# Expert tiles of a mixture-of-experts stage: a four-tile hardware loop replaced by 72 tiles written out

## The chip, the cores and the metric

The kernel runs on one core of one Trainium2 chip. The metric is the device time in microseconds of one launch. Three runs of the kernel before gave 3253.64, 3254.18 and 3255.38, so the median is 3254.18 us. One further execution was profiled: it took 3254.9 us, and the trace spans 3253.2 us from its first to its last instruction. Times inside the trace are microseconds from the start of that span.

## What is computed

Two post-layernorm transformer layers over 16 x 512 = 8192 tokens of width 128. The part that matters here is the feed-forward of the first layer, a mixture of 8 experts with the two best per token:

```python
logits = x @ router_w.T + router_b
topv, topi = top_k(logits, 2)
gates = softmax(topv)
for e in range(8):
    w = sum(gates * (topi == e))
    h = silu(x @ gate_w[e].T) * (x @ up_w[e].T)      # 128 -> 512
    out += (h @ down_w[e].T) * w                     # 512 -> 128
```

Before it come an attention of 4 heads and a layernorm, behind it a layernorm, an attention of 16 heads with rotary positions and a distance bias, a layernorm, a feed-forward with values rounded to a 4-bit grid, and a last layernorm.

## The kernel before, in words

The phases run one after the other, each in a block of its own that ends in a barrier of all engines. `moe_phase` routes the tokens, copies each token's row to two places of a buffer in HBM (`moe_rows`, sorted by expert and padded so that a tile of 256 slots has one expert; POOL's scatter, line 809), and then works through NJ = 72 tiles of 256 rows. Which expert a tile has is known only at run time: TensorE reads it from the table `moe_expert_of` into a register (`expert(j)`, line 902), and the register then takes part in the address of each expert weight.

For one tile the work is, in this order:
- SP loads 256 rows into `moe_in` (line 853).
- TensorE turns them with two transposes into `moe_rT_ps` (`turn`, line 874). ScalarE writes the rounded half (line 926), VectorE the remainder (line 967).
- `hide` is 24 matmuls of 256 columns (lines 93 to 95: every product is made of three f16 passes) in two halves, `hf` = 0 and 1, each with a gate and an up part. ScalarE applies silu (line 933), VectorE multiplies (line 974), ScalarE rounds (line 939), POOL forms the remainder `moe_h_lo` (line 863).
- `result` is 24 matmuls of 128 columns (lines 895 to 897) that need both halves of `moe_h_lo`. ScalarE copies the sum (line 945) and issues the store (line 947).

TensorE's order is written out by hand with a lead of two tiles. Its step j is: read the expert of j+1, `turn(j + 2)`, `hide(j + 1)`, `result(j)`. Every buffer exists twice, chosen by r = j % 2.

The steps of every engine are run by a helper `tiles` (line 836). It writes out steps 0 and 1, then a hardware loop (`Fori`, line 843) of 17 iterations with four steps each for 2 to 69, then steps 70 and 71. Each of the five engines has its own loop with its own counter. The step numbers inside the loop are registers, so the values that its waits compare with are computed at run time too (lines 38, 871 and 889). At a step with `opens` set TensorE reads two experts, its own and the next one's; at the others it reads only the next one's and takes its own from the register of the step before:

```python
def step(j, r, opens):
    e = expert(j) if opens else loaded_expert[0]
    if has(j, 1, NJ):
        e_next = loaded_expert[0] = expert(j + 1)
```

`opens` is set at steps 0, 1, 70 and 71 and at the first of the four steps in the loop.

Of the kernel before, what the change touches and what calls it, by code (L numbers as in the profile page):

```python
# [34 lines left out]
def wait(eng, sem, value):  # L35

    if not isinstance(value, int) or value > 0:
        eng.wait_ge(sem, value)
# [557 lines left out]
def expert_tiles(n_tokens, n_experts):  # L596

    most = (2 * n_tokens + n_experts * (SLOTS - 1)) // SLOTS
    return most + most % 2

def moe_phase(nc, io, per):
# [13 lines left out]
    NJ = expert_tiles(NT * P, E)  # L616
    xs = nc.dram_tensor("moe_rows", [NJ * SLOTS, D], F32, kind="Internal").ap()
    ys = nc.dram_tensor("moe_results", [NJ * SLOTS, D], F32, kind="Internal").ap()
    with ExitStack() as ctx:
# [194 lines left out]
        with ExitStack() as part:  # L814
# [18 lines left out]
            xs_t = xs.rearrange("(j c p) d -> j p c d", c=2, p=P)  # L833
            ys_t = ys.rearrange("(j c p) d -> j p c d", c=2, p=P)

            def tiles(eng, step):

                step(0, 0, True)
                step(1, 1, True)  # L840
                fours = (NJ - 4) // 4
                if fours:
                    with eng.Fori(0, fours) as m:
                        for k in range(4):
                            step(4 * m + (2 + k), k % 2, k == 0)
                for j in range(2 + 4 * fours, NJ):
                    step(j, j % 2, True)

            @block.sync
            def _(sp):  # L850
                def step(j, r, opens):
                    wait(sp, turned, j - 1)
                    sp.dma_start(rows[:, r, :, :], xs_t[j]).then_inc(loaded[r], 16)
                tiles(sp, step)

            @block.gpsimd
            def _(pool):
                def step(j, r, opens):
                    for hf in range(2):
                        n = 2 * j + hf  # L860
                        wait(pool, y_mm, j - 1)
                        pool.wait_ge(h_hi_done, n + 1)
                        pool.tensor_tensor(h_lo[:, r, 2 * hf:2 * hf + 2, :],  # L863
                                           h32[:, hf, :].rearrange("p (c s) -> p c s", c=2),
                                           h_hi[:, r, 2 * hf:2 * hf + 2, :], ALU.subtract).then_inc(h_lo_done, 1)
                tiles(pool, step)

            @block.tensor
            def _(pe):
                def turn(j, r):  # L870
                    pe.wait_ge(loaded[r], 16 * (j // 2 + 1))
                    wait(pe, rT_lo_done, j - 1)
                    for c in range(2):
                        mm = pe.transpose(rT_ps[r][:, c * P:(c + 1) * P], rows[:, r, c, :], ident[:, :])  # L874
                    mm.then_inc(turned, 1)

                def hide(j, r, e):
                    pe.wait_ge(rT_lo_done, j + 1)
                    for hf in range(2):
                        wait(pe, h_done, 2 * j + hf - 1)  # L880
                        for m, ps in ((0, g_ps[hf]), (1, u_ps[hf])):
                            for c in range(2):
                                f = slice((2 * hf + c) * P, (2 * hf + c + 1) * P)
                                mm = three_passes(pe, ps[:, c, :], w_hi[:, m, e, f], w_lo[:, m, e, f],
                                                  rT_hi[:, r, :], rT_lo[:, r, :])
                        mm.then_inc(hidden, 1)

                def result(j, r, e):
                    pe.wait_ge(h_lo_done, 2 * j + 2)
                    wait(pe, res_done, j - 1)  # L890
                    for c in range(2):
                        s = slice(c * P, (c + 1) * P)
                        for f in range(FC):
                            n = slice(f * P, (f + 1) * P)
                            pe.matmul(y_ps[r][:, c, :], h_hi[:, r, f, s], w_hi[:, 2, e, n], start=(f == 0), stop=False)
                            pe.matmul(y_ps[r][:, c, :], h_lo[:, r, f, s], w_hi[:, 2, e, n], start=False, stop=False)
                            mm = pe.matmul(y_ps[r][:, c, :], h_hi[:, r, f, s], w_lo[:, 2, e, n], start=False,
                                           stop=(f == FC - 1))
                    mm.then_inc(y_mm, 1)

                def expert(j):
                    return pe.value_load(expert_of[0:1, bass.ds(j, 1)], min_val=0, max_val=E - 1)

                loaded_expert = [None]
# [5 lines that stand above are left out]
                    if has(j, 2, NJ):  # L910
                        turn(j + 2, r)
                    if has(j, 1, NJ):
                        hide(j + 1, 1 - r, e_next)
                    result(j, r, e)

                turn(0, 0)
                turn(1, 1)
                hide(0, 0, expert(0))
                tiles(pe, step)

            @block.scalar
            def _(act):
                def split_rows(j, r):
                    act.wait_ge(turned, j + 1)
                    wait(act, hidden, 2 * j - 2)
                    act.activation(rT_hi[:, r, :], rT_ps[r][:, :], ACT.Copy).then_inc(rT_hi_done, 1)  # L926

                def hide(j, r):
                    for hf in range(2):
                        n = 2 * j + hf  # L930
                        act.wait_ge(hidden, n + 1)
                        wait(act, h_done, n - 1)
                        act.activation(act_out[:, hf, :], g_ps[hf][:, :, :].rearrange("p c s -> p (c s)"),
                                       ACT.Silu, scale=1.0 / WS).then_inc(silu_done, 1)
                    for hf in range(2):
                        n = 2 * j + hf
                        act.wait_ge(h_done, n + 1)
                        wait(act, y_mm, j - 1)
                        act.activation(h_hi[:, r, 2 * hf:2 * hf + 2, :],  # L939
                                       h32[:, hf, :].rearrange("p (c s) -> p c s", c=2), ACT.Copy).then_inc(h_hi_done, 1)  # L940

                def result(j, r):
                    act.wait_ge(y_mm, j + 1)
                    wait(act, stored[r], 16 * (j // 2))
                    act.activation(res[:, r, :, :], y_ps[r][:, :, :], ACT.Copy, scale=1.0 / WS).then_inc(res_done, 1)
                    act.wait_ge(res_done, j + 1)
                    act.dma_start(ys_t[j], res[:, r, :, :]).then_inc(stored[r], 16)

                def step(j, r, opens):
                    if has(j, 2, NJ):  # L950
                        split_rows(j + 2, r)
                    if has(j, 1, NJ):
                        hide(j + 1, 1 - r)
                    result(j, r)

                split_rows(0, 0)
                split_rows(1, 1)
                hide(0, 0)
                tiles(act, step)
                for r in range(2):  # L960
                    act.wait_ge(stored[r], 16 * (NJ // 2))

            @block.vector
            def _(dve):
                def split_rows(j, r):
                    dve.wait_ge(rT_hi_done, j + 1)
                    dve.tensor_tensor(rT_lo[:, r, :], rT_ps[r][:, :], rT_hi[:, r, :], ALU.subtract).then_inc(rT_lo_done, 1)  # L967

                def hide(j, r):
                    for hf in range(2):  # L970
                        n = 2 * j + hf
                        dve.wait_ge(silu_done, n + 1)
                        wait(dve, h_lo_done, n - 1)
                        dve.scalar_tensor_tensor(h32[:, hf, :], u_ps[hf][:, :, :].rearrange("p c s -> p (c s)"),
                                                 1.0 / WS, act_out[:, hf, :], ALU.mult, ALU.mult).then_inc(h_done, 1)

                def step(j, r, opens):
                    if has(j, 2, NJ):
                        split_rows(j + 2, r)
                    if has(j, 1, NJ):  # L980
                        hide(j + 1, 1 - r)

                split_rows(0, 0)
                split_rows(1, 1)
                hide(0, 0)
                tiles(dve, step)
    return ys

# [1081 lines left out]
```

## Time and profile before

| what | us |
|---|---|
| median of three runs | 3254.18 |
| profiled execution, its own time | 3254.9 |
| its span | 3253.2 |
| expert tiles, first transpose to the barrier behind them | 722.8 to 1067 |
| the loop of 17 iterations on TensorE | 740.7 to 1055.3 |

The profile names PE (TensorE's matmuls), PEld (its weight loads, which overlap them), DVE (VectorE), ACT (ScalarE), POOL (GpSimd) and SP (the queue of loads). A q behind an engine's name is its instruction queue, where register arithmetic, branches and reads of a table into a register are executed. "Idle before" is the time that an engine had nothing to do ahead of an instruction, with what released it; "issue" means that the profile shows nothing that it waited for. The ends of matmuls are modelled, so the distance between two starts is the sounder measure, and it is the one used here.

### The profile page before, as it was taken

The page shows a single profiled execution, that of the slowest core. Times are in us where ns is not written, and L with a number is a line of the kernel's source. Part 1 is how long each engine was busy: PE and PEld are TensorE (multiplying, and loading weights), DVE is VectorE, ACT ScalarE, POOL GpSimd, SP SyncE. Part 2 cuts the span into 40 slices and gives each one's busy share as a digit, 9 for nine tenths or more (in the row PEclk, how much of TensorE's full clock was granted, in tenths as well). Part 3 has the DMA queues.
Part 4 walks back from the last instruction along what each step waited for, and adds up shares of the span by engine and source line. Part 5 has one row for each costly group of instructions (what it writes and reads, how often), then busy time and mean ns, then how long its engine had stood idle before and what let it go on. Part 6 is the DMA issues. An engine that isn't in the chain of part 4 may idle for free.

```text
span 3253.2 us, 64128 instructions
## 1 busy us (share of the span) xinstructions
PE 2717.2 (84%) x19037; PEld 1490.0 (46%) x19038; DVE 2122.1 (65%) x5366; ACT 1945.7 (60%) x4518; POOL 2017.8 (62%) x2001
## 2 busy tenths in 40 slices
PE   1999942019999049999999999999999999999994
PEld 1333322008888025555555555555555555555552
DVE  5799985003333536777777776776777777777772
ACT  1444422006666447777777777777777777777761
POOL 0011111764445078888888888888888888888742
PEclk8999955559999569999999999999999999999995
DMA  4000015111121112222222222222222221221110
GB/s 117 1 1 0 0 52 204 52 50 56 55 58 53 36 51 68 60 60 63 53 69 60 53 64 58 63 64 56 57 66 59 61 63 51 70 62 53 53 43 7
DMA packets 163893, 180.61 MB, mean 56 GB/s; under 512 B 38128, under 2 KB 101552, under 8 KB 162352
## 3 DMA queue, kind: packets, MB, share of 16 engines
q1 hardware_dynamic: 135856, 151.22, 16.3%
q0 software_dynamic: 8192, 16.79, 1.9%
q10 hardware_dynamic: 19584, 9.44, 1.0%
q8 instruction: 124, 2.03, 0.3%
q14 instruction: 137, 1.12, 0.1%
HBM read 74.04 MB, written 36.18 MB: 34 GB/s over the span
## 4 chain that ended last, share of the span: by engine, by line
PE 59%; POOL 3%; issue 1%; ACT 1%; DVE 1%; DMA 0%; SPq 0%; ACTq 0%; POOLq 0%; DVEq 0%
PE a_turned L1352 15%; PE a_mixed L1364 15%; PE a_score L1342 11%; PE a_work L1314 3%; PE a_work L93 2%; PE a_work L95 2%; PE a_work L94 2%; PE tl_side L1386 2%; PE tl_side L1417 1%; PE tl_side L1423 1%; PE tl_side L1379 1%; POOL tl_got L1899 0%; DMA a_qk_sw<-a_qk 0%; POOL a_qk_lo L1889 0%; POOL a_qk L1883 0%
## 5 line engine op out<-in xcount | busy, mean ns | idle before, releaser
L1615 DVE CUSTOM_DVE_ANT_0 a_score<-a_score,a_bias 128x512 f32<-128x512 f32 x1024 | 689.1, 715 | 322.5 <-PE a_score L1342 320.7
L1492 ACT ACTIVATE a_prob<-a_score,a_neg_max 128x512 f32<-128x512 f32 x1024 | 692.0, 685 | 25.8 <-DVE a_neg_max L1615 23.7
L1352 PE MATMUL a_turned<-ident,a_prob 128*128 128x128 f32 x4096 | 560.3, 280 | 0.0
L1501 ACT ACTIVATE a_pT<-a_turned 128x512 f32<-128x512 f32 x512 | 305.8, 597 | 421.8 <-PE a_turned L1352 419.3
L1364 PE MATMUL a_mixed<-a_pT,a_v 128*64 128x512 f32 x2048 | 552.0, 618 | 1.8 <-DVE a_attT L1641 1.5
L1352 PEld LDWEIGHTS a_turned<-ident,a_prob 128*128 128x128 f32 x4096 | 439.3, 141 | 217.8 <-issue 209.3
L1889 POOL TENSOR_TENSOR a_qk_lo<-a_qk,a_qk_hi 128x512 f16<-128x512 f32 x256 | 296.8, 1160 | 239.9 <-ACT a_qk_hi L1508 237.2
L1625 DVE COPY a_pT<-a_turned 128x512 f32<-128x512 f32 x512 | 350.7, 685 | 0.7 <-PE a_turned L1352 0.7
L1880 POOL TENSOR_TENSOR a_qk<-a_qk,a_cc 128x512 f32<-128x512 f32 x256 | 326.8, 1277 | 20.2 <-DMA a_qk_sw<-a_qk 19.4
L1883 POOL TENSOR_TENSOR a_qk<-a_qk,a_qk_sw 128x512 f32<-128x512 f32 x256 | 325.4, 1271 | 20.1
L1881 POOL TENSOR_TENSOR a_qk_sw<-a_qk_sw,a_ss 128x512 f32<-128x512 f32 x256 | 326.8, 1277 | 0.0
L863 POOL TENSOR_TENSOR moe_h_lo<-moe_h,moe_h_hi 128x512 f16<-128x512 f32 x144 | 163.5, 1156 | 180.6 <-ACT moe_h_hi L939 180.6
L489 POOL TENSOR_TENSOR a_piece<-a_piece 128x512 f32<-128x512 f32 x16 | 24.3, 1517 | 380.1 <-ACT a_piece L401 380.1
L967 DVE TENSOR_TENSOR moe_rT_lo<-moe_rT_ps,moe_rT_hi 128x256 f16<-128x256 f32 x72 | 30.5, 424 | 323.8 <-ACT moe_rT_hi L926 323.8
L1342 PE MATMUL a_score<-a_qk_hi 64*128 64x512 f16 x1024 | 200.4, 388 | 12.8 <-POOL a_qk_lo L1889 9.3
L1492 ACT ACTIVATION_READ_ACCUMULATOR a_prob<-a_score,a_neg_max 128x1 f32 x1024 | 209.7, 205 | 0.0
L874 PE MATMUL moe_rT_ps<-ident,moe_in 128*128 128x128 f32 x144 | 30.0, 291 | 209.6 <-DMA moe_in<-moe_rows 189.7
L1342 PE MATMUL a_score<-a_qk_hi,a_qk_lo 64*128 64x512 f16 x1024 | 195.1, 378 | 0.0
L1342 PE MATMUL a_score<-a_qk_lo,a_qk_hi 64*128 64x512 f16 x1024 | 195.1, 378 | 0.0
L809 POOL DMA_INDIRECT moe_rows<-x_tok,moe_dest x128 | 122.8, 959 | 105.3 <-issue 105.3
L1342 PEld LDWEIGHTS a_score<-a_qk_hi 64*128 64x128 f16 x1024 | 49.2, 93 | 295.0 <-ACT a_prob L1492 175.4
L926 ACT ACTIVATE moe_rT_hi<-moe_rT_ps 128x256 f16<-128x256 f32 x72 | 27.6, 383 | 248.1 <-PE moe_rT_ps L874 211.1
(306 smaller groups left out, 6281.6 us busy)
## 6 DMA issues: line engine op xcount, KB each, us to landing
a_qk_sw<-a_qk SPq DMA_DIRECT2D x1024, 64.0 KB
a_rden_bc<-a_rden_rows SPq DMA_DIRECT2D x256, 128.0 KB
moe_rows<-moe_zero SPq DMA_DIRECT2D x9, 1024.0 KB, 12.2
moe_in<-moe_rows SPq DMA_DIRECT2D x72, 128.0 KB, 2.1
moe_results<-moe_res ACTq DMA_DIRECT2D x72, 128.0 KB, 1.9
a_rden_rows<-a_rden_T SPq DMA_DIRECT2D x512, 1.0 KB
ld_stage<-in_xT_dram SPq DMA_DIRECT2D x16, 256.0 KB, 2.9
x_rows<-x_tok SPq DMA_DIRECT2D x16, 256.0 KB, 2.3
```

The lines of the kernel that those rows point to most:

```text
L863: pool.tensor_tensor(h_lo[:, r, 2 * hf:2 * hf + 2, :], h32[:, hf, :].rearrange("p (c s) -> p c s", c=2), h_hi[:, r, 2 * hf:2 * hf + 2, :], ...
L1342: mm = pe.matmul(score[(2 * n + h) % 3][:, :], wq[rows, r, 0, q], xk[rows, r, 1, :], start=(a == 0), stop=(a == 2))
L1352: mm = pe.transpose(turned[h][:, c, :], prob[:, p % 2, h, c * P:(c + 1) * P], ident[:, :])
L1364: mm = pe.matmul(mixed[d, :], v32[:, c, d], pT[:, r, h, c, :], start=(c == 0), stop=(c == QT - 1))
L1492: act.activation(prob[:, p % 2, h, :], score[(2 * n + h) % 3][:, :], ACT.Exp, bias=neg_max[:, p, h:h + 1], scale=-1.0, accum_out=sums[:, g ...
L1501: act.activation(pT[:, g % 2, 0, :, p * P:(p + 1) * P], turned[0][:, :, :], ACT.Copy).then_inc(pT0_done, 1)
L1615: dve.tensor_tensor_reduce(out=bank[:, :], in0=bank[:, :], in1=bias[:, 2 * g + h, j:j + S], scale=-UNSCALE, scalar=BIG, op0=ALU.add, op1=A ...
L1625: dve.tensor_copy(pT[:, g % 2, 1, :, p * P:(p + 1) * P], turned[1][:, :, :]).then_inc(pT1_done, 1)
L1880: pool.tensor_tensor(a, a, cc[:, :], ALU.mult).then_inc(rope_step, 1)
L1881: pool.tensor_tensor(y, y, ss[:, :], ALU.mult).then_inc(rope_step, 1)
L1883: pool.tensor_tensor(a, a, y, ALU.add).then_inc(rope_step, 1)
L1889: pool.tensor_tensor(qk_lo[:, r, m, :], qk32[:, r, m, :], qk_hi[:, r, m, :], ALU.subtract).then_inc(rope_lo_done, 1)
```

## The change

`tiles` no longer takes the engine and no longer makes a loop: every engine gets all 72 steps written out with constant step numbers, and `opens` is true for step 0 alone.

```diff
-            def tiles(eng, step):
-
-
-                step(0, 0, True)
-                step(1, 1, True)
-                fours = (NJ - 4) // 4
-                if fours:
-                    with eng.Fori(0, fours) as m:
-                        for k in range(4):
-                            step(4 * m + (2 + k), k % 2, k == 0)
-                for j in range(2 + 4 * fours, NJ):
-                    step(j, j % 2, True)
+            def tiles(step):
+
+
+                for j in range(NJ):
+                    step(j, j % 2, j == 0)
```

The five calls change from `tiles(sp, step)`, `tiles(pool, step)`, `tiles(pe, step)`, `tiles(act, step)` and `tiles(dve, step)` to `tiles(step)`. Nothing else changes: the same matmuls, transfers, buffers and waits in the same order.

## Rows read from the trace of the kernel before

**Rows 1.** Head of the page.
```profile
span 3253.2 us, 64128 instructions
```

**Rows 2.** Busy time, the loop: us, PE, PEld, DVE, ACT, POOL, PEclk, DMA share, GB/s.
```profile
741.00:1055.00 314.00, 295.31 (x3400) 265.57 (x3398) 122.88 (x204) 197.69 (x407) 153.62 (x136) 1.00 0.19 56
```

**Rows 3.** Who waited for whom, 741 to 1055: us in total, times, longest.
```profile
POOL moe_h_lo L863 <- ACT moe_h_hi L939: 160.4, 68, 3.4
...
ACT moe_silu L933 <- PE moe_u_ps L95: 47.0, 85, 0.8
...
PE moe_rT_ps L874 <- issue: 18.9, 17, 1.3
```

**Rows 4.** Timeline of PE, one iteration: start, length, operation, [idle before].
```profile
850.92 0.22 PE L897 MATMUL moe_y_ps<-moe_w_lo,moe_h_hi 128*128 x1
852.27 0.30 PE L874 MATMUL moe_rT_ps<-ident,moe_in 128*128 128x128 f32 x1 [1.13 <-issue]
...
856.44 0.22 PE L897 MATMUL moe_y_ps<-moe_w_lo,moe_h_hi 128*128 x1
856.61 0.30 PE L874 MATMUL moe_rT_ps<-ident,moe_in 128*128 128x128 f32 x1
...
860.76 0.22 PE L897 MATMUL moe_y_ps<-moe_w_lo,moe_h_hi 128*128 x1
...
865.25 0.30 PE L874 MATMUL moe_rT_ps<-ident,moe_in 128*128 128x128 f32 x1
...
870.75 0.30 PE L874 MATMUL moe_rT_ps<-ident,moe_in 128*128 128x128 f32 x1 [1.09 <-issue]
```

**Rows 5.** TensorE's instruction queue at that edge, 850 to 852.2, lines 843 and 902.
```profile
L843 PEldq COMPARE_BRANCH  x1: 218/218/218, 850.2 to 850.2; - x1
...
L902 PEldq TENSOR_LOAD <-moe_expert_of x2: 298/298/298, 850.6 to 851.4; - x2
```

**Rows 6.** Register work of TensorE's waits in the loop, 741 to 1055, ns min/median/max.
```profile
L871 PEldq FUSED_REGOPS  x67: 95/97/101, 744.8 to 1050.0; - x67
...
L38 PEldq FUSED_REGOPS  x67: 42/42/47, 745.1 to 1050.3; - x67
```

**Rows 7.** DMA queues, 741 to 758: the first iteration of the loop.
```profile
q8 instruction: 2, 0.03, 0.8%
```

**Rows 8.** DMA queues, 758 to 1055: all queues that moved anything, the other 16 iterations.
```profile
q10 hardware_dynamic: 17408, 8.39, 9.7%
q1 hardware_dynamic: 16864, 8.13, 9.5%
```

**Rows 9.** DMA queues, 1220 to 3253: instruction transfers of the written-out second layer.
```profile
q8 instruction: 110, 1.80, 0.4%
```

**Rows 10.** Timeline of PE: the way into the loop, its first iteration, its end.
```profile
729.14 0.27 PE L95 MATMUL moe_u_ps<-moe_rT_lo,moe_w_hi 128*128 128x256 f16 x1
729.25 0.27 PE L874 MATMUL moe_rT_ps<-ident,moe_in 128*128 128x128 f32 x1
...
735.56 0.30 PE L874 MATMUL moe_rT_ps<-ident,moe_in 128*128 128x128 f32 x1 [0.73 <-issue]
...
740.73 0.30 PE L874 MATMUL moe_rT_ps<-ident,moe_in 128*128 128x128 f32 x1 [0.80 <-issue]
...
754.12 0.30 PE L874 MATMUL moe_rT_ps<-ident,moe_in 128*128 128x128 f32 x1
...
759.78 0.30 PE L874 MATMUL moe_rT_ps<-ident,moe_in 128*128 128x128 f32 x1 [1.28 <-issue]
...
1055.34 0.28 PE L93 MATMUL moe_g_ps<-moe_rT_hi,moe_w_hi 128*128 128x256 f16 x1 [0.71 <-DVE moe_h L974]
```

**Rows 11.** Timelines of POOL and PE: the remainders of one tile, and the first result matmul behind.
```profile
856.55 2.27 POOL L863 TENSOR_TENSOR moe_h_lo<-moe_h,moe_h_hi 128x512 f16<-128x512 f32 x2 [3.26 <-ACT moe_h_hi L939]
...
859.47 0.22 PE L895 MATMUL moe_y_ps<-moe_w_hi,moe_h_hi 128*128 x1
```

**Rows 12.** Timeline of POOL in its written-out scatter.
```profile
698.99 0.97 POOL L809 DMA_INDIRECT moe_rows<-x_tok,moe_dest  x1 [3.09 <-issue]
```

More of the change, by code:

```diff
@@ L853, in step @@
                     sp.dma_start(rows[:, r, :, :], xs_t[j]).then_inc(loaded[r], 16)
-                tiles(sp, step)
+                tiles(step)
             @block.gpsimd
@@ L865, in step @@
                                            h_hi[:, r, 2 * hf:2 * hf + 2, :], ALU.subtract).then_inc(h_lo_done, 1)
-                tiles(pool, step)
+                tiles(step)
             @block.tensor
@@ L918, in _ @@
                 hide(0, 0, expert(0))
-                tiles(pe, step)
+                tiles(step)
             @block.scalar
@@ L958, in _ @@
                 hide(0, 0)
-                tiles(act, step)
+                tiles(step)
                 for r in range(2):
@@ L985, in _ @@
                 hide(0, 0)
-                tiles(dve, step)
+                tiles(step)
     return ys
```

## Prediction

> **What bounds the kernel.** The page's head gives the span, 3253.2 us [rows 1]. The change touches one stage, so the next view is the busy time by stage. In the loop, 741 to 1055, TensorE is busy 295.3 of 314 us, ScalarE 197.7, POOL 153.6 and VectorE 122.9, at a granted clock of 1.00, the 2.4 GHz level, throughout [rows 2]. So TensorE bounds the stage, and what matters is only what fills its remaining 19 us. The waits say it in one row: TensorE's transposes waited 18.9 us in 17 pieces, for "issue", that is for nothing that another engine or a DMA had to deliver [rows 3]. There are 17 pieces and 17 iterations. The long waits of POOL and ScalarE in the same view are for TensorE's pace and cost nothing.
>
> The timeline places the pieces. In the iteration shown the last result matmul of a tile starts at 850.92 and the next transpose at 852.27, 1.35 us later; inside the iteration the same step takes 856.61 - 856.44 = 0.17 us [rows 4]. An edge therefore costs 1.18 us over an ordinary tile border. The iteration lasts 870.75 - 852.27 = 18.48 us.
>
> What the edge consists of is in TensorE's instruction queue. At 850.2 it branches (218 ns), then it renews its counter; at 850.6 and 851.4 it reads two table entries of 298 ns each [rows 5]. The distance of the reads shows that one read with its register work holds the queue for about 0.8 us. The branch part is about 850.6 - 850.2 = 0.4 us. Together that is 1.2 us, the measured excess. So an edge is a second read (0.8) and a branch (0.4), in a queue that has no lead to hide them in.
>
> **The change, part by part.**
>
> *Branch and counter, 17 times.* They go on all five engines. On the four others they had lain beside TensorE's work and are counted at nothing: those engines wait for TensorE for much of the stage [rows 3].
>
> *The second read.* It goes at 17 iterations and at steps 1, 70 and 71. At step 71 it gives nothing: TensorE is there waiting for POOL's last remainders. One read a tile stays.
>
> *Register work of the waits.* With constant step numbers the computed wait values go: 97 + 42 ns in two instructions [rows 6], and two or three more of that size (for the result's wait and the table's address), so about 0.2 us of queue time a tile by durations alone. This matters because the queue, not the array, seems to set the ordinary border too. A tile's own matmuls take 856.44 - 852.27 = 4.17 us from first to last start, 860.76 - 856.61 = 4.15 us in the tile behind it [rows 4]; a transpose behind a hidden matmul, where the queue is ahead, starts 729.25 - 729.14 = 0.11 us after it [rows 10]. Within the loop the border is 0.17. I bound the new border by 0.06 (the spacing of two result matmuls would be the floor) and 0.17 (nothing gained), and take 0.13, nearer to the 0.11 because the transpose is the same instruction. A tile is then 4.15 + 0.13 = 4.28 us.
>
> *New code to fetch.* The loop's code arrived once: two transfers of the instruction queue q8 in its first iteration [rows 7], and none at all in the following 16, where only the two data queues moved anything [rows 8]. Written out, every four tiles bring their own two transfers, 32 more or so. As a load on the DMA engines this is nothing: the second layer fetches 110 such blocks for 0.4% of their time [rows 9]. The question is the queue. The first iteration of the loop is the nearest row, since it ran through new code: from 740.73 to 759.78 it took 19.05 us where later ones took 18.48, so 0.57 us more for two transfers; its first three tiles average (754.12 - 740.73) / 3 = 4.46 us, where a later tile takes (865.25 - 852.27) / 3 = 4.33 [rows 4, 10]. In those 0.13 us a tile the queue was already late at every border, so each delay showed. After the change it has some 0.2 us a tile in hand from the register work, more than the 0.13, and a lead that can build up. I take the fetches as hidden (0), and keep the whole price, 16 x 0.57 = 9 us, for the range.
>
> The Trainium skill, "Runtime: NRT & Kernel Launch", section "Instruction fetch mechanics", says that crossing from one 16 KiB block of instructions to the next is mostly hidden, since the sequencer fetches ahead while it executes. By that rule the fetch term is 0. The trace's 0.57 us for a first pass speaks against "hidden" wherever the queue has no lead.
>
> *The other engines at the new pace.* The result matmuls need both remainders from POOL. These end at 856.55 + 2.27 = 858.82 and the first result matmul starts at 859.47, so 0.65 us are spare [rows 11]. A tile that is 0.05 us shorter takes 0.05 of them, and no delay accumulates over the three tiles inside an iteration: their borders stay at one size. ScalarE waits for the second half's matmuls at most borders (47.0 us in 85 waits), 0.5 us at a time [rows 3]. It has the least room and is late next, but at 4.28 us a tile it is not reached.
>
> *Sum.*
> - The loop: 1055.34 - 740.73 = 314.6 us for 68 tiles [rows 10] becomes 68 x 4.28 = 291.0: -23.6 us.
> - Its opening edge (idle 0.80 at 740.73, start to start about 1.0) becomes a border: -0.9 us.
> - The second read at step 1 (idle 0.73 at 735.56): -0.8 us. The one at step 70 lies within the 314.6.
> - The end of the stage, from the last hidden matmuls to the barrier, and everything behind it move forward as they are: 0.
>
> Together -25.3 us. The profiled execution's own time, 3254.9 us, would be 3229.6; it lies 0.7 us above the median of the runs shown, so from the median I get 3254.18 - 25.3 = 3228.9 us. The measurement of this kernel can tell about 0.2%, 6.5 us, from no change.
>
> **The bounds.** With the border at 0.06 the tile is 4.21 us and the sum -30. With the border unchanged the tile is 4.33 and the sum -22. With every tile at the first iteration's 4.46 us, which is new code without any gain from the registers, the loop takes 303.3 us and the sum is -13.
>
> **The rivals.**
>
> *The queue still sets the pace, and new code slows it* (3241 us). The register work saved is less than I count, or the delays of new blocks come in pieces larger than the lead. For it: the first iteration. Against it: that iteration still had the register arithmetic. The price is the last bound: 4.46 us a tile, -13 us.
>
> *Fetch stalls, slower than before.* TensorE consumes a block of code in about two tiles, 8.5 us; in the second layer it takes 2033 / 110 = 18.5 us over one [rows 9], twice as long. If its fetch came too late at each of the 32 new blocks, each would be a hole. The trace has one long hole in written-out code that it explains with nothing: POOL stood 3.09 us in the scatter [rows 12]. Thirty-two of those are 99 us, and 3254 + 99 - 25 = 3328 us. It decides from 25.3 / 32 = 0.8 us a block on. Against it: the two blocks fetched in the loop's first iteration came at this same pace and cost 0.57 us together.
>
> *Another chain takes the edges* (3250 us). The edge may be the moment in which ScalarE or POOL catches up, and without it they would be late: the wait moves and some 4 us of gain are left. For it: ScalarE's room is only 0.5 us a tile. Against it: no border or result matmul inside an iteration shows a wait for them.
>
> *It does not do what it says*: if TensorE's second read or the address arithmetic stays in the written-out steps, only the branches go, 17 x 0.4 = 7 us, 3247 us. The diff sets `opens` for step 0 alone, so I give this little.
>
> **How the numbers follow.** Forecast (3224 to 3233): 0.66. Queue-bound at 3241, with what lies between: 0.21. Fetch stalls: 0.06. Another chain: 0.04. Not as said: 0.03. The time given is the forecast's. The range goes from 3223 (-31, just past the border at 0.06) to 3243 (the queue-bound case and 2 us more); it leaves out some 0.15. Faster by over 0.2%, that is under 3247.7: forecast, queue-bound, and most of the last rival, 0.90. Within 0.2%: 0.04. Slower: 0.06.
>
> **What would show it.** No branch and no table reads in pairs beyond step 0; the 17 pieces of "issue" before the transposes gone; the distance between transposes 4.25 to 4.31 us everywhere; about 32 more q8 transfers between 722 and 1040; the last result matmul of the stage near 1038.5; the second layer as long as before. Wrong it would be if the distances alternate with the blocks (long every second tile), if the result matmuls wait for POOL, or if ScalarE's waits for TensorE vanish.

## The result, and the profile after

The changed kernel takes 3226.97 us (median of 6 runs, 3224.50 to 3231.92), against 3254.22 us for the kernel before in the same comparison (6 runs, 3253.45 to 3257.45). The ratio is 0.9917, with a 95% interval from 0.9905 to 0.993: faster by 0.8%, 27.2 us. The forecast was 3228.9 us, 25.3 us less, with a range from 3223 to 3243. The profiled execution took 3226.89 us, 28.0 less than the one of before.

Page of the changed kernel, head and the queue that brings TensorE's code:

```profile
span 3225.2 us, 62953 instructions
...
q8 instruction: 157, 2.57, 0.4%
```

Busy time in a stretch that holds nearly all tiles, columns as in [rows 2], and then its DMA queues:

```profile
741.00:1027.00 286.00, 286.00 (x3381) 262.76 (x3379) 122.60 (x204) 195.25 (x405) 152.50 (x135) 1.00 0.22 63
```

```profile
q10 hardware_dynamic: 18452, 8.89, 10.7%
q1 hardware_dynamic: 17687, 8.53, 10.3%
q8 instruction: 34, 0.56, 0.8%
q14 instruction: 10, 0.08, 0.1%
```

TensorE is busy in all of the 286 us, where [rows 2] had 295.3 of 314. The view of the waits has no row for TensorE in this stretch; the 18.9 us of [rows 3] are gone. TensorE's code arrives in 34 transfers of q8, where [rows 8] had none, and their load on the DMA engines is 0.8%. That is about the estimate of 32 more. The 10 of q14 are code of the other engines: `others_only` below, in which TensorE alone keeps its loop, has 10 on q14 and 2 on q8 in the same stretch.

Timeline of TensorE, the entry, three tile borders and the end (start, length, operation; lines 888 to 890 are the result matmuls, 867 the transposes):

```profile
738.80 0.28 PE L867 MATMUL moe_rT_ps<-ident,moe_in 128*128 128x128 f32 x1
...
908.49 0.22 PE L890 MATMUL moe_y_ps<-moe_w_lo,moe_h_hi 128*128 x1
908.59 0.30 PE L867 MATMUL moe_rT_ps<-ident,moe_in 128*128 128x128 f32 x1
...
912.74 0.22 PE L890 MATMUL moe_y_ps<-moe_w_lo,moe_h_hi 128*128 x1
912.79 0.39 PE L867 MATMUL moe_rT_ps<-ident,moe_in 128*128 128x128 f32 x2
...
916.92 0.22 PE L890 MATMUL moe_y_ps<-moe_w_lo,moe_h_hi 128*128 x1
917.03 0.41 PE L867 MATMUL moe_rT_ps<-ident,moe_in 128*128 128x128 f32 x2
...
1027.32 0.28 PE L93 MATMUL moe_g_ps<-moe_rT_hi,moe_w_hi 128*128 128x256 f16 x1
```

Steps 2 to 69 take 1027.32 - 738.80 = 288.5 us, 4.24 us a tile, in place of 314.6 [rows 10]. The borders are 0.10, 0.05 and 0.11 us here, where [rows 4] had 0.17 and 1.35. They alternate: one is 0.06, the next 0.08 to 0.17, through most of the stage (up to 0.22 in its last tiles), and a block of code is used up in about two tiles.

The table reads of TensorE's queue, one a tile, single:

```profile
L895 PEldq TENSOR_LOAD <-moe_expert_of x69: 296/301/312, 737.8 to 1026.3; - x69
```

The 28.0 us between the two profiled executions divide as follows. The first transpose comes 0.2 us earlier; it lies ahead of the changed steps. From there to the transpose of step 1 it is 0.8 us less (the second read of step 1); from step 1 to step 2 0.9 less (the loop's first edge); the 68 tiles 26.1 less; the last tile, to the last result matmul, 0.5 less. The rest of the kernel is 0.5 us longer.

### The profile page after: what moved, and what is told of

Read it like the earlier page. It is cut to its first block, busy times and chain, and to the rows that moved or that the text cites. A ratio compares the mean times of both kernels' runs of the same rounds, so it can differ in the third digit from the quotient of the medians.

```text
span 3225.2 us, 62953 instructions
## 1 busy us (share of the span) xinstructions
PE 2703.4 (84%) x19037; PEld 1484.9 (46%) x19037; DVE 2122.5 (66%) x5366; ACT 1945.6 (60%) x4518; POOL 2022.9 (63%) x2001
## 4 chain that ended last, share of the span: by engine, by line
PE 62%; issue 1%; POOL 1%; DVE 1%; ACT 1%; DMA 0%; SPq 0%; ACTq 0%; POOLq 0%; DVEq 0%
PE a_turned L1345 16%; PE a_mixed L1357 16%; PE a_score L1335 12%; PE a_work L1307 4%; PE a_work L93 3%; PE a_work L95 3%; PE a_work L94 3%; PE tl_side L1379 2%; PE tl_side L1410 1%; PE tl_side L1416 1%; PE tl_side L1372 1%; PE tl_side L1401 0%; PE tl_side L1390 0%; POOL tl_got L1892 0%; POOL tl_root L1915 0%
## 5 line engine op out<-in xcount | busy, mean ns | idle before, releaser
L1501 ACT ACTIVATE a_qk_hi<-a_qk 128x512 f16<-128x512 f32 x256 | 162.0, 633 | 6.8 <-POOL a_qk L1876 6.8
```

## The experiments

All runs are listed with the distance from the transpose of step 2 to the first hidden matmul of tile 71 in the timeline, here called the loop, which does not scatter as the whole launch does. Times are medians where there are several runs; a ratio is to runs of the kernel before on the same chip. Those have medians from 3252.3 to 3254.2 us, so the ratios compare better than the times.

| kernel | us | ratio to before (95%) | loop, us | borders, us |
|---|---|---|---|---|
| before | 3254.2 | | 314.6 | mostly 1.31 to 1.35 at edges, else 0.15 to 0.22 |
| after | 3227.0 | 0.9917 (0.9905 to 0.993) | 288.5 | 0.06 and 0.08 to 0.22 in turn |
| pe_only | 3228.6 | 0.9924 (0.9908 to 0.9941) | 291.2 | 0.05 to 0.30 |
| others_only | 3253.2 | 1.0001 (0.9991 to 1.0011) | 315.4 | as before |
| loop_one_read | 3239.4 | 0.9957 (0.994 to 0.9973) | 302.4 | 0.61 at edges, 0.24, 0.16, 0.15 |
| out_two_reads | 3235.7 | 0.9946 (0.993 to 0.9963) | 298.2 | 0.61 to 0.84 at double reads, else 0.06 to 0.14 |
| out_two_reads_all | 3262.2, one run | | 322.7 | 0.47 to 0.69, 0.58 on average |
| loop8 | 3243.9 | 0.9972 (0.9963 to 0.9982) | 305.1 | 1.32 to 1.35 at edges |
| loop16 | 3261.6 | 1.0031 (1.002 to 1.0041) | 324.5 | 4.6 to 5.0 at edges, else 0.3 |
| loop16_hint | 3253.4, one run | | 315.0 | 1.7 to 1.8 at edges, else mostly 0.3 to 0.4 |
| out_one_read_ever | 3220.0, one run | | 284.6 | 0.06 everywhere |
| before_dve_lo | 3248.7 | 0.9985 (0.9976 to 0.9995) | 310.6 | 1.28 at edges, 0.22, 0.08, 0.09 |
| loop_one_read_dve_lo | 3236.9, one run | | 299.4 | 0.5 at edges, else 0.07 to 0.23 |
| dve_lo | 3217.6 | 0.9895 (0.9878 to 0.9911) | 284.6 | 0.06 everywhere |

**Whose loop matters.** `pe_only` writes the steps out for TensorE alone, `others_only` for the four others alone (the same edit in their blocks).

```diff
-                tiles(pe, step)
+                written_out(step)
```

> TensorE alone has its 72 steps written out with one read a tile; SP, POOL, ScalarE and VectorE keep their loops. Theory (the edges are TensorE's own instruction queue): the whole gain, 3227 us +- 2, the distance from the transpose of tile step 2 to the last hidden matmuls (314.6 us before, 288.5 after) 288.5 to 289.5. Rival (the loops of the other engines hold TensorE up, or need the edge to catch up): half the gain or less, 3240 us or more, with waits of TensorE for ScalarE or POOL.

> The mirror of the run before: SP, POOL, ScalarE and VectorE written out, TensorE keeps its loop of 17 iterations. Theory: no gain, 3254 us +- 2, 17 waits of the transposes for nothing shown, 314.6 us of loop within 1. Rival (the others' loops count): 3240 us or less.

The four other loops gave nothing where TensorE kept its own (1.0001), and TensorE's queue has its 17 waits as in [rows 3]:

```profile
PE moe_rT_ps L878 <- issue: 18.2, 17, 1.2
```

TensorE alone gave almost everything (0.9924, where all five gave 0.9917). Its loop was 291.2 us, though, not 288.5 to 289.5, so the theory missed by 2 us. Every fourth tile takes 4.5 us. In that tile the remainders end closer to the result matmuls that they release (timelines of POOL and TensorE, `pe_only`; lines 899 to 901 are result matmuls):

```profile
879.89 2.27 POOL L867 TENSOR_TENSOR moe_h_lo<-moe_h,moe_h_hi 128x512 f16<-128x512 f32 x2 [2.23 <-ACT moe_h_hi L943]
...
882.40 0.22 PE L899 MATMUL moe_y_ps<-moe_w_hi,moe_h_hi 128*128 x1
...
883.83 0.22 PE L901 MATMUL moe_y_ps<-moe_w_lo,moe_h_hi 128*128 x1
```

POOL ends at 882.16, 0.24 us ahead of the first result matmul, and the 24 matmuls take 1.43 us from first to last start in place of 1.28. The array never waited at the first matmul. But the queue had stood at the release for over 0.4 us, so its lead was short and it ran dry among the next ones. The only thing in which this kernel differs from the changed one is the loops of the four others: worth nothing while TensorE had a loop, they cost 2.7 us once it has none.

**Read or branch.** `loop_one_read` keeps all loops and carries the expert's register across the edge:

```diff
-                    e = expert(j) if opens else loaded_expert[0]
+                    if isinstance(j, int) and j == 0:
+                        e = expert(0)
+                    elif (in_loop and opens) or (isinstance(j, int) and j == NJ - 2):
+                        e = pe.snap(carried, min_val=0, max_val=E - 1)
+                    else:
+                        e = loaded_expert[0]
...
+                    if (isinstance(j, int) and j == 1) or (in_loop and loaded_expert[1] == 3):
+                        pe.reg_mov(carried, e_next)
```

> The loop of before on all engines, but TensorE keeps the expert of the next tile in a register across the edge, so that every step but 0 reads one table entry. Theory (an edge is 0.8 us of read and 0.4 us of branch): the border at an edge falls from 1.35 to about 0.6 us, at step 1 and step 70 by 0.7 to 0.8, in all 17 x 0.77 + 1.5 = 14.6 us less than before, 3239.6 us, loop 301 us. Rival (the edge is the branch and what follows it, and the read is hidden): under 4 us less, 3250 or more.

```profile
900.25 0.22 PE L897 MATMUL moe_y_ps<-moe_w_lo,moe_h_hi 128*128 x1
900.86 0.30 PE L874 MATMUL moe_rT_ps<-ident,moe_in 128*128 128x128 f32 x1 [0.39 <-issue]
...
905.01 0.22 PE L897 MATMUL moe_y_ps<-moe_w_lo,moe_h_hi 128*128 x1
905.25 0.30 PE L874 MATMUL moe_rT_ps<-ident,moe_in 128*128 128x128 f32 x1
```

In its timeline the edge is 0.61 us and the border behind it 0.24. So of the 1.35 us of an edge 0.74 were the second read, and of the 1.18 of excess 0.44 remain for the branch. The gain was 3252.9 - 3239.4 = 13.5 us over its own runs of the kernel before, where 14.6 were expected, and the loop 302.4 us where 301 was. The price list of an edge in the prediction (0.8 and 0.4) holds to within a tenth of a microsecond.

`out_two_reads` puts the reads back into the written-out kernel:

```diff
-                    step(j, j % 2, j == 0)
+                    step(j, j % 2, j in (0, 1, NJ - 2, NJ - 1) or j % 4 == 2)
```

> Written out as in the change, but with the second table read at all steps that had it before (1, every fourth from 2 to 70, and 71). Theory: no branch, but 19 reads of about 0.7 us that the queue has no lead for: 13 us more than the changed kernel, 3240 us, with borders of 0.75 to 0.85 us at those steps and 0.06 to 0.17 elsewhere. Rival (the branch is the cost of an edge, and reads are hidden): 3227 to 3230 us.

```profile
895.26 0.22 PE L890 MATMUL moe_y_ps<-moe_w_lo,moe_h_hi 128*128 x1
895.88 0.30 PE L867 MATMUL moe_rT_ps<-ident,moe_in 128*128 128x128 f32 x1 [0.40 <-issue]
...
900.03 0.22 PE L890 MATMUL moe_y_ps<-moe_w_lo,moe_h_hi 128*128 x1
900.08 0.28 PE L867 MATMUL moe_rT_ps<-ident,moe_in 128*128 128x128 f32 x1
```

The reads show, without any branch: 0.62 us here. They cost 298.2 - 288.5 = 9.7 us in the loop, 0.6 each for 17, where 0.7 to 0.8 were expected.

With two reads at every step (`opens` always true):

> Written out, with two table reads at every step. Theory (queue and array are level, so a read of 0.7 us shows in full): a border of 0.75 us at every tile, 70 x 0.65 = 45 us more than the changed kernel, 3272 us. Rival (the queue has a lead of half a microsecond that hides most of a read when it comes alone): under 20 us more.

Neither number was met. The loop is 322.7 us, so a second read at each tile costs (322.7 - 288.5) / 68 = 0.50 us. In the written-out code a read with its register work holds the queue for 0.65 us or a little more, not the 0.8 of the loop:

```profile
L895 PEldq TENSOR_LOAD <-moe_expert_of x2: 304/304/305, 881.7 to 882.4; - x2
```

The missing 0.15 us are time that the queue of the changed kernel had in hand, where the theory had it level with the array. There it stands at the wait of each tile's results, 0.15 us on average, until POOL is done; with two reads at every tile it doesn't stand there at all.

**How much code a loop may hold.** `loop8` and `loop16` have longer bodies, of eight and sixteen steps:

```diff
-                fours = (NJ - 4) // 4
+                fours = 64 // 8
...
-                        for k in range(4):
-                            step(4 * m + (2 + k), k % 2, k == 0)
+                        for k in range(8):
+                            step(8 * m + (2 + k), k % 2, k == 0)
```

> The loop of before with eight steps an iteration in place of four: 8 iterations for steps 2 to 65, steps 66 to 71 written out, two reads at the first step of an iteration and at 66, 70 and 71. Theory (1.18 us an edge, code that is fetched once): eight edges fewer, 9 us less than before, 3245 us; q8 transfers for about one iteration (4 to 6) and then none until the end. Rival (a body of more than 256 instructions is fetched anew in each iteration, at a cost): edges longer than 1.35 us, q8 transfers all along, 3250 or more.

> Sixteen steps an iteration: 4 iterations for steps 2 to 65, the rest as in the run with eight. Theory, if the code stays: 12 edges fewer, 14 us less than before, 3240 us, edges of 1.35 us. Rival, if a body of about 2150 instructions no longer stays on the engine: q8 transfers in every iteration as in the written-out kernel, and at each of the 3 taken branches a hole of 2 to 4 us, since the code at the top has to come first: 3246 to 3252 us.

Eight steps behaved as the theory said: 3243.9 us, edges as before, no instruction transfer between 772 and 1028. With sixteen the rival came, and stronger than priced. TensorE's timeline at an edge of `loop16`, and then the branches of its instruction queue (ns, min/median/max; the smallest is the last one, which is not taken):

```profile
890.17 0.22 PE L897 MATMUL moe_y_ps<-moe_w_lo,moe_h_hi 128*128 x1
894.81 0.45 PE L874 MATMUL moe_rT_ps<-ident,moe_in 128*128 128x128 f32 x1 [4.42 <-issue]
```

```profile
L843 PEldq COMPARE_BRANCH  x4: 83/3597/3794, 811.4 to 1046.0; - x4
```

The branch takes 3.6 us in place of 0.218 [rows 5], and from 758 to 1050 there are 36 q8 transfers. `loop16_hint` names the branch ahead of time:

```diff
-                    with eng.Fori(0, fours) as m:
+                    with nc.Fori(0, fours, engines=[eng.engine], hint_back_edge=eng is nc.tensor) as m:
```

```profile
L843 PEldq COMPARE_BRANCH  x4: 83/354/390, 810.6 to 1031.4; - x4
```

The branch falls to 0.354 us and the edge from 4.6 to 1.7 us, with the same 36 transfers. So the 3.6 us were the fetch of the target's code, made late. The loop is 315.0 us (314 or less was expected), since its ordinary borders are 0.3 to 0.4 us, as in `loop16`. That fits a loop's register work together with code that is new each time, but no run separates the two.

**What sets the ordinary border.** `dve_lo` is the changed kernel with the second half's remainder moved from POOL to VectorE, with a semaphore of its own (POOL's step, VectorE's `hide`, TensorE's `result`):

```diff
-                    for hf in range(2):
+                    for hf in range(1):
...
                 def hide(j, r):
...
-                        wait(dve, h_lo_done, n - 1)
+                        wait(dve, (h_lo_done, h_lo1_done)[hf], j)
...
+                    wait(dve, y_mm, j - 1)
+                    dve.wait_ge(h_hi_done, 2 * j + 2)
+                    dve.tensor_tensor(h_lo[:, r, 2:4, :], h32[:, 1, :].rearrange("p (c s) -> p c s", c=2),
+                                      h_hi[:, r, 2:4, :], ALU.subtract).then_inc(h_lo1_done, 1)
...
                 def result(j, r, e):
-                    pe.wait_ge(h_lo_done, 2 * j + 2)
+                    pe.wait_ge(h_lo_done, j + 1)
+                    pe.wait_ge(h_lo1_done, j + 1)
```

> The changed kernel with the second half's remainder on VectorE in place of POOL, so that the result matmuls are released about half a microsecond earlier. Theory (in the changed kernel POOL's remainder releases TensorE's queue and so limits its lead, which the block crossings then use up): all borders at 0.06 us, loop 68 x 4.19 = 285 us in place of 288.5, 3 us less than the changed kernel, 3224 us. Rival (the borders of 0.11 to 0.17 come from the crossings whatever the lead): the borders alternate as before, loop 288.5. Second rival: VectorE, held up by the wait for ScalarE, makes the rows late: more than 289 us.

One tile of it, in the timelines of POOL, VectorE and TensorE, and its borders:

```profile
893.91 1.15 POOL L856 TENSOR_TENSOR moe_h_lo<-moe_h,moe_h_hi 128x512 f16<-128x512 f32 x1 [3.03 <-ACT moe_h_hi L933]
...
894.74 0.87 DVE L972 TENSOR_TENSOR moe_h_lo<-moe_h,moe_h_hi 128x512 f16<-128x512 f32 x1 [0.77 <-ACT moe_h_hi L933]
...
896.64 0.22 PE L889 MATMUL moe_y_ps<-moe_w_hi,moe_h_hi 128*128 x1
...
897.92 0.22 PE L891 MATMUL moe_y_ps<-moe_w_lo,moe_h_hi 128*128 x1
897.98 0.28 PE L867 MATMUL moe_rT_ps<-ident,moe_in 128*128 128x128 f32 x1
...
902.11 0.22 PE L891 MATMUL moe_y_ps<-moe_w_lo,moe_h_hi 128*128 x1
902.17 0.28 PE L867 MATMUL moe_rT_ps<-ident,moe_in 128*128 128x128 f32 x1
```

The last remainder ends at 895.61, 1.03 us ahead of the result matmul, and every border is 0.06 us. The loop is 284.6 us against 285 expected. The changed kernel's own lines for the same, to compare:

```profile
908.66 2.27 POOL L856 TENSOR_TENSOR moe_h_lo<-moe_h,moe_h_hi 128x512 f16<-128x512 f32 x2 [1.92 <-ACT moe_h_hi L932]
...
911.45 0.22 PE L888 MATMUL moe_y_ps<-moe_w_hi,moe_h_hi 128*128 x1
```

POOL ends at 910.93, 0.52 us ahead, less than the 0.65 of [rows 11]. The first instruction of TensorE's queue that belongs to the results starts within 0.05 us of that, at 911.0 (it takes 46 ns):

```profile
L888 PEldq FUSED_REGOPS  x1: 46/46/46, 911.0 to 911.0; - x1
```

It does so at 67 of 68 tiles. The pause of the queue between its instruction before and this one is 0.08 to 0.4 us; at the same place in `dve_lo` it is always 0.055. So in the changed kernel the queue does stand at POOL's release, and in `dve_lo`, with as many instructions in the queue (30 a tile), it doesn't. `dve_lo` beats both kernels: 3217.6 us, ratio 0.9895. By the two ratios that is 0.0022 x 3254 = 7 us less than the changed kernel. Of these 3.9 are the loop, and 1.4 lie in the first tiles and the last, where TensorE does wait for the remainder (0.38 us in place of 0.97 at the first). The rest lies in stages that the edit does not touch, or in the scatter of the measurement, and is not explained. The expectation, 3 us less than the changed kernel, holds for the loop alone.

`out_one_read_ever` takes the other side away. It reads the table once, and uses the expert weights of tile 0's expert throughout. With the expert fixed, its addresses are computed once too, so more goes than the reads: TensorE's queue has 3 instructions a tile, its waits, where the changed kernel has 30.

```diff
-                        e_next = loaded_expert[0] = expert(j + 1)
+                        e_next = loaded_expert[0] = e
```

> The changed kernel with a single table read, at step 0, whose expert then serves every tile, so that the expert weights used are not those of the tile. Theory (one read a tile is what leaves the queue without a lead at the crossings): all borders at 0.06 us, loop 285 us in place of 288.5. Rival (POOL's release sets the lead whatever comes ahead of it): borders alternate as in the changed kernel, 288 us.

Its loop is 284.6 us too, with 0.06 at every border and POOL's release 0.46 us ahead, no earlier than in the changed kernel. So either remedy suffices, an earlier release or a queue with next to nothing to do: the border is what the two leave of the lead. The rival, that the release alone sets it, fell. That the one read is what matters is not shown, since the address arithmetic went with it. That the crossings of blocks cost something whatever the lead is refuted by `dve_lo`, which has as many of them (34 transfers) and no late border.

`before_dve_lo` makes the same edit in the kernel before:

> The kernel before, loops and all, with the second half's remainder on VectorE in place of POOL. Theory of the prediction (the sum of TensorE's queue work, 4.33 us a tile, sets the ordinary border of 0.17 in the loop): the earlier release changes no border, the loop stays at 314.6 us within 1; 1 to 2 us come at the stage's start and end: 3252.5 us. Rival (POOL's remainder releases the queue in the loop too, and the queue has room behind it): borders of 0.06 to 0.12 inside the iterations, loop 307 to 310 us, 3246 us.

```profile
902.62 0.22 PE L898 MATMUL moe_y_ps<-moe_w_lo,moe_h_hi 128*128 x1
903.90 0.30 PE L874 MATMUL moe_rT_ps<-ident,moe_in 128*128 128x128 f32 x1 [1.06 <-issue]
...
908.05 0.22 PE L898 MATMUL moe_y_ps<-moe_w_lo,moe_h_hi 128*128 x1
908.28 0.30 PE L874 MATMUL moe_rT_ps<-ident,moe_in 128*128 128x128 f32 x1
...
912.43 0.22 PE L898 MATMUL moe_y_ps<-moe_w_lo,moe_h_hi 128*128 x1
912.51 0.30 PE L874 MATMUL moe_rT_ps<-ident,moe_in 128*128 128x128 f32 x1
```

The number of the first theory was missed: the loop's ordinary borders go from 0.17 to 0.08 us two times of three, and the loop from 314.6 to 310.6. But the run does not show that POOL held the queue, since the edit changed the queue's work as well. The computed wait value `2 * j + 2` became `j + 1`, and its register instructions (line 889 of the kernel before) are gone; one wait an iteration came in their place (line 890 of `before_dve_lo`):

```profile
L889 PEldq ALU_OP  x51: 32/32/32, 747.3 to 1052.3; - x51
L889 PEldq FUSED_REGOPS  x17: 42/42/42, 742.8 to 1039.3; - x17
...
L890 PEldq EVENT_SEMAPHORE  x17: 51/51/51, 741.2 to 1033.9; - x17
```

That makes 51 instructions fewer. Each holds the queue for 0.09 us to the next one's start, 4.7 us in all, more than the 4.0 that the loop lost. And in the kernel before the queue does not stand at the results' wait: at all but the first tile of an iteration the pause there is 0.055 us, the same as in `before_dve_lo`, and at the first POOL is done 1.8 us ahead. So the record is for the prediction's theory here: in the loop the queue works without a stop, and its work sets the border. A run with the earlier release and unchanged register work was not made.

> The loop with one table read a step, and the second remainder on VectorE. It is the run before with the second read gone. Theory: loop 302.4 us as in the loop with one read alone. Rival: 295 to 298 us, since the queue, once released early, hides part of the branch too.

It came between the two, 299.4 us with edges of 0.5. The same edit takes 34 instructions out of the queue against `loop_one_read`, about 3.2 us, and the loop is 3.0 us shorter, so nothing is left for the earlier release to have hidden.

## Why the prediction was right, and where it was not

*What bounds the stage, and the edge.* This held. TensorE's queue, at 17 edges of 1.18 us, of which 0.74 a second read and 0.44 a branch (predicted 0.8 and 0.4). `pe_only`, `others_only` and `loop_one_read` show it each from its own side. In written-out code a second read is cheaper, 0.6 us when it comes at every fourth tile.

*The opening edge and step 1.* Predicted -0.9 and -0.8 us, measured -0.9 and -0.8.

*The loop term, the one mis-sized.* Predicted 68 x 4.28 = 291.0 us, measured 288.5 (4.24 a tile). The border was taken as 0.13 us, nearer to the 0.11 of the transpose behind a hidden matmul than to the floor of 0.06 that the bounds had named. That 0.11 was misread. It belongs to the matmul ahead and not to the transpose: a result matmul behind a hidden one starts 0.10 to 0.11 us later too, and behind a result matmul the transpose can come after 0.06.

```profile
911.35 0.27 PE L95 MATMUL moe_u_ps<-moe_rT_lo,moe_w_hi 128*128 128x256 f16 x1
911.45 0.22 PE L888 MATMUL moe_y_ps<-moe_w_hi,moe_h_hi 128*128 x1
911.51 0.22 PE L889 MATMUL moe_y_ps<-moe_w_hi,moe_h_lo 128*128 x1
```

The floor is what half the borders reach and `dve_lo` reaches everywhere; the average is 0.09. That is 2.5 of the 27.2 us.

*Why the border shrinks.* Half of this step held. That the queue's work "seems to set the ordinary border too" is what the record shows of the kernel before, whose queue never stands at POOL's release. For the kernel after, the prediction let less register work shrink the border and named nothing that would set it next. What the runs showed is that the queue then comes to the results' wait too early, stands there until POOL's remainder is ready, 0.15 us on average, and gathers its lead only from then on; the border is what the queue work up to the next transpose leaves of this lead. That the sum came out near is in part luck: 0.13 was a choice between two values, one of them misread, and this second limit stood in neither.

*The other engines at the new pace.* "POOL's 0.65 us are spare" was right of the array and wrong of the queue: the array never waits for a remainder between the first tile and the last, and yet moving half of it gives 3.9 us in the changed kernel. Counting the loops of the four others at nothing was right for the kernel before (`others_only`) and not for the kernel after: 2.7 us of the loop (`pe_only`).

*New code.* Predicted hidden, with 9 us kept for the range. Nearly so: 34 transfers, and the whole distance of the changed kernel to one without any late border is 288.5 - 284.6 = 3.9 us. The price taken from the first iteration was right for the queue: 0.57 us for two blocks, and in the changed kernel the queue's records show pauses that are 0.05 to 0.16 us longer than the shortest of their kind, at much the same places of each block, 0.3 us a block (10.9 us in all; the kernel before has 0.9). What hides most of it is the lead. The prediction's own sign of being wrong, distances that alternate with the blocks, did come, with 4.20 to 4.35 us in place of 4.25 to 4.31. But the long borders don't stay with the crossings, as they fall now in the tile of the crossing and now in the other; and POOL's release alternates with them, 0.45 us ahead of the results before most long borders and 0.5 to 0.6 before the short ones. Whether crossings start the alternation or it keeps itself up is open. With the rule of the Trainium skill, "Runtime: NRT & Kernel Launch", section "Instruction fetch mechanics", that a crossing is mostly hidden, the trace agrees: at most 3.9 / 34 = 0.11 us a block reached the array.

*The rivals.* The stall of 0.8 us or more a block did not come; the hole of POOL in [rows 12] is there in the changed kernel as well and belongs to the scatter. The queue-bound case (3241) and the case of another chain (3250) did not come either, though POOL's release, of the latter case, is what limits the queue now.

*The end of the stage* was put at 0 and gave -0.5 us, and the stages behind +0.5. In the other runs the same two vary by as much, so neither is laid to the change.

## What to carry to other kernels

Where an engine with a long instruction queue is the bound, its idle pieces marked "issue" are queue work, and they are priced by the queue's own records: here a table read holds it for 0.65 to 0.8 us, of which 0.5 to 0.75 reached the array, and a taken branch costs 0.4. Carrying a register across the edge took half of the gain without any new code; writing the steps out took the other half; and a release half a microsecond earlier, of a wait at which the array never stood, gave what was left. Before an edit is taken as a test of one cause, its effect on the queue is counted: three of the edits here also removed register instructions, and their gain would otherwise have been put down to the release or to the read. A loop is lengthened only as far as its body stays on the engine: eight tiles were better than four, sixteen worse than either; with the branch announced, sixteen were level with four (3253.4 us in one run).

## What the runs showed of the hardware

- The same taken branch takes 0.218 us with bodies of four tiles, and 3.6 us with sixteen, whose code is fetched again in each iteration (36 transfers); announced, it takes 0.354 us. The size at which it turns lies between eight and sixteen tiles here. The Trainium skill, "Runtime: NRT & Kernel Launch", section "Instruction fetch mechanics", has the mechanism: a taken branch whose target is outside the current window of two pages waits for the fetch of the target page. The stall in `loop16` agrees. The size of the window does not: the body of eight tiles, which takes four to five transfers of 16,384 bytes, was not fetched again between 772 and 1028, and its edges cost 1.32 to 1.35 us as with four.
- A hole of 4.6 us costs more than itself. In `loop16` (busy time by stretch, columns as in [rows 2]) TensorE's granted clock falls in the hole from the 2.4 GHz level (1.00) to the 1.2 GHz level, so that the next stretch has 0.52 on average with TensorE busy throughout, and is back at 1.00 in the third:

```profile
890.00:895.00 5.00, 0.58 (x8) 0.43 (x6) 0.41 (x1) 1.10 (x3) 2.26 (x2) 0.80 0.12 33
895.00:900.00 5.00, 5.00 (x25) 3.60 (x25) 1.12 (x2) 0.98 (x2) 0.00 (x0) 0.52 0.09 26
900.00:905.00 5.00, 5.00 (x65) 4.63 (x64) 1.80 (x3) 3.33 (x7) 2.27 (x2) 1.00 0.20 56
```

  Between 895 and 900 it runs 25 matmuls, between 900 and 905 it runs 65. The edges of 1.35 us in the kernel before never lowered it.
- An instruction that waits in TensorE's queue costs time even if it is released before the array comes to it, since nothing behind it is prepared meanwhile (`pe_only`: released 0.24 us ahead, and 0.15 us lost among the matmuls behind; `dve_lo`: released 1.03 us ahead, and none lost).
